# Attention's first batch reordered, and the last chunks of a combination weighed and stored by tiles

## The diff under test

In attention's opening, the values' projection of batch 0 is cut into its two halves, with a pair of scores between them, and every later pair of scores stands one projection earlier in TensorE's order; VectorE's order of reductions follows. The four DMAs that place the high part of batch 1's keys are issued by ScalarE in place of SyncE. In the combination, the last chunk's shared output goes by tile into banks of its own, with a semaphore count for each tile; VectorE adds and SyncE stores it tile by tile. VectorE weighs chunk 14 before it adds the outputs of chunk 13, and weighs chunk 15 after the outputs of chunk 14. For the last chunk GpSimd's second pair of gathers waits for the same count as its first.

```diff
@@ -1701,7 +1701,8 @@
             for i in range(1, R):
                 attn.place_minus(sync, kt[i], minus_placed)
             place_q(1)
-            place_k(1)
+            sync.wait_ge(k_lo_done, 2)
+            attn.place(sync, k_split, K_PARTS, "lo", kt[1], k_placed[1])
             load(3)
             place_maxima(0)
             place_k(2)
@@ -1813,6 +1814,8 @@
             keep_values(0)
             split_q(1)
             split_k(1)
+            act.wait_ge(k_hi_done, 2)
+            attn.place(act, k_split, K_PARTS, "hi", kt[1], k_placed[1])
             keep_values(1)
             split_zt(2)
             max_rows(0)
@@ -1927,16 +1930,15 @@
                 dve.sem_inc(done, 1)
             maxima(0, 0)
             split_zt(1)
-            maxima(0, 1)
-            maxima(0, 2)
+            for p in range(1, 4):
+                maxima(0, p)
             split_q(1)
-            maxima(0, 3)
+            maxima(0, 4)
             split_k(1)
-            maxima(0, 4)
-            maxima(0, 5)
+            for p in range(5, 7):
+                maxima(0, p)
             split_zt(2)
-            for p in range(6, PAIRS):
-                maxima(0, p)
+            maxima(0, 7)
             split_max(0)
             for p in range(LEAD - PAIRS):
                 maxima(1, p)
@@ -2008,14 +2010,15 @@
                                           (zt_hi[:, c, :], zt_lo[:, c, :]), c == 0, c == 1)
                 mm.then_inc(q_done, 1)
 
-            def project_v(n):
+            def project_v(n, some=range(J)):
                 pe.wait_ge(q_lo_done, n + 1)
-                for j in range(J):
+                for j in some:
                     cols = slice(j * P, (j + 1) * P)
                     for c in range(2):
                         mm = three_passes(pe, even_bank(n)[:, j, :], (ct_hi[:, c, cols], ct_lo[:, c, cols]),
                                           (w_hi[:, c, 2 * D:3 * D], w_lo[:, c, 2 * D:3 * D]), c == 0, c == 1)
-                mm.then_inc(v_done, 1)
+                if some.stop == J:
+                    mm.then_inc(v_done, 1)
 
             def scores(n, p):
                 u = n % R
@@ -2127,16 +2130,17 @@
             scores(0, 0)
             transpose_z(1)
             scores(0, 1)
-            project_v(0)
+            project_v(0, range(1))
             scores(0, 2)
+            project_v(0, range(1, J))
+            scores(0, 3)
             project_q(1)
-            scores(0, 3)
+            scores(0, 4)
             project_k(1)
-            scores(0, 4)
+            scores(0, 5)
             project_v(1)
-            scores(0, 5)
+            scores(0, 6)
             transpose_z(2)
-            scores(0, 6)
             scores(0, 7)
             project_k(2)
             turn_max(0)
@@ -3090,6 +3094,7 @@
     HR, GR = 4, 4
     RR = 4
     HEAD = 3
+    LAST = CHUNKS - 1
 
     def sem(name):
         return sem_of("c_" + name)
@@ -3104,6 +3109,8 @@
     x_stored, prob_done = sem("x_stored"), sem("prob_done")
     hid_done, gelu_hi, gelu_full, gelu_lo = sem("hid_done"), sem("gelu_hi"), sem("gelu_full"), sem("gelu_lo")
     y_done, weighed, x_added = sem("y_done"), sem("weighed"), sem("x_added")
+    last_done, last_added = sem("last_done"), sem("last_added")
+    y_last = [y[LAST % 2][:, 0, :]] + [hid[t][:, 0:D] for t in range(1, T)]
     out_tiles = out.rearrange("b (j p) d -> p (b j) d", p=P)
 
     def on_sync(sync):
@@ -3116,6 +3123,10 @@
         def store(n):
             sync.wait_ge(x_added, n + 1)
             sync.dma_start(out_tiles[:, T * n:T * (n + 1), :], x_all[:, T * n:T * (n + 1), :]).then_inc(x_stored, 16)
+
+        def store_last(t):
+            sync.wait_ge(last_added, t + 1)
+            sync.dma_start(out_tiles[:, T * LAST + t, :], x_all[:, T * LAST + t, :]).then_inc(x_stored, 16)
 
         sync.wait_ge(experts.y_done, S.PAIR_TILES)
         for n in range(HEAD, HEAD + 2):
@@ -3125,8 +3136,9 @@
                 load(n + 2)
             if n >= 1:
                 store(n - 1)
-        store(CHUNKS - 1)
-        sync.wait_ge(x_stored, 16 * CHUNKS)
+        for t in range(T):
+            store_last(t)
+        sync.wait_ge(x_stored, 16 * (CHUNKS - 1 + T))
 
     def on_gpsimd(pool):
         for u in range(2):
@@ -3134,7 +3146,7 @@
         for n in range(CHUNKS):
             after(pool, weighed, T * TOP * (n - RR + 1))
             for t in range(T):
-                after(pool, gelu_hi, KF * n + (KF // T) * t - 1)
+                after(pool, gelu_hi, KF * n + (KF // T) * (t if n < LAST else 0) - 1)
                 for k in range(TOP):
                     pool.indirect_dma_start(rows[n % RR][:, t * TOP + k, :], None, y_rows,
                                             bass.IndirectOffsetOnAxis(ap=M.pos[:, T * n + t, k:k + 1], axis=0)).then_inc(gathered[n % RR], 16)
@@ -3170,15 +3182,25 @@
                 dve.wait_ge(gelu_full, n * KF + m + 1)
                 dve.tensor_tensor(g_lo[n % 2][:, m, :], g_full[:, m % GR, :], g_hi[n % 2][:, m, :], ALU.subtract).then_inc(gelu_lo, 1)
 
+        def weigh_one(n, k, t):
+            dve.wait_ge(gathered[n % RR], 16 * T * TOP * (n // RR + 1))
+            if k > 0:
+                dve.wait_ge(weighed, T * (TOP * n + k))
+            xs = x_all[:, T * n + t, :]
+            dve.scalar_tensor_tensor(out=xs, in0=rows[n % RR][:, t * TOP + k, :], scalar=M.prob[:, T * n + t, k:k + 1], in1=xs,
+                                     op0=ALU.mult, op1=ALU.add).then_inc(weighed, 1)
+
         def weigh(n):
-            dve.wait_ge(gathered[n % RR], 16 * T * TOP * (n // RR + 1))
             for k in range(TOP):
-                if k > 0:
-                    dve.wait_ge(weighed, T * (TOP * n + k))
                 for t in range(T):
-                    xs = x_all[:, T * n + t, :]
-                    dve.scalar_tensor_tensor(out=xs, in0=rows[n % RR][:, t * TOP + k, :], scalar=M.prob[:, T * n + t, k:k + 1], in1=xs,
-                                             op0=ALU.mult, op1=ALU.add).then_inc(weighed, 1)
+                    weigh_one(n, k, t)
+
+        def outputs_last(t):
+            dve.wait_ge(weighed, T * TOP * CHUNKS)
+            dve.wait_ge(last_done, t + 1)
+            xs = x_all[:, T * LAST + t, :]
+            dve.scalar_tensor_tensor(out=xs, in0=y_last[t], scalar=M.half_tanh[:, 0:1], in1=xs, op0=ALU.mult,
+                                     op1=ALU.add).then_inc(last_added, 1)
 
         def outputs(n):
             dve.wait_ge(weighed, T * TOP * (n + 1))
@@ -3187,14 +3209,19 @@
             dve.scalar_tensor_tensor(out=xs, in0=y[n % 2], scalar=M.half_tanh[:, 0:1], in1=xs, op0=ALU.mult,
                                      op1=ALU.add).then_inc(x_added, 1)
 
-        for n in range(CHUNKS + 1):
-            if n < CHUNKS:
-                hidden(n)
+        for n in range(CHUNKS):
+            hidden(n)
             if n == 0:
                 probabilities()
+            if 1 <= n < LAST:
+                weigh(n - 1)
+            if n == LAST - 1:
+                weigh(n)
             if n >= 1:
-                weigh(n - 1)
                 outputs(n - 1)
+        weigh(LAST)
+        for t in range(T):
+            outputs_last(t)
 
     def on_tensor(pe):
         def hidden(n, u, tokens):
@@ -3212,11 +3239,14 @@
             after(pe, x_added, n - 1)
             for t in range(T):
                 cols = slice(t * P, (t + 1) * P)
-                out_y = y[u][:, t, :]
+                out_y = y_last[t] if n == LAST else y[u][:, t, :]
                 for m in range(KF):
                     mm = three_passes(pe, out_y, (g_hi[u][:, m, cols], g_lo[u][:, m, cols]),
                                       (w2_hi[:, m, :], w2_lo[:, m, :]), m == 0, m == KF - 1)
-            mm.then_inc(y_done, 1)
+                if n == LAST:
+                    mm.then_inc(last_done, 1)
+            if n < LAST:
+                mm.then_inc(y_done, 1)
 
         pe.wait_ge(experts.last_lo, 1)
         hidden(0, 0, kept[0])
```

## The program it belongs to

```python
# attention: x is normalised, ctx gives keys and values, 16 heads of 16
q = query @ Wq; kv = key_value @ Wkv; k, v = kv[..., :H], kv[..., H:]
scores = jnp.einsum('bhsd,bhtd->bhst', q * scale, k)
probs = jax.nn.softmax(scores, axis=-1)
y = jnp.einsum('bhst,bhtd->bhsd', probs, v); out = y @ Wc
...
# mixture: 8 experts, the best 2 of each token, and 2 shared ones
moe_out = jnp.einsum('ne,end->nd', comb, y)
return (shared_out + moe_out)          # x = x + tanh(g) * this
```

## Where the time went without the edit

| | |
|---|---|
| median of 3 runs | 1164.19 us (1163.86 to 1167.85) |
| the profiled execution, its own time | 1170.03 us |
| its span | 1168.4 us |
| PE busy | 1088.0 us (93%) |
| DVE busy | 872.9 us (75%) |
| ACT busy | 698.0 us (60%) |
| POOL busy | 439.9 us (38%) |
| mean granted TensorE clock | 0.953 |

### Its profile

The page is one execution under the profiler, slowest core; times in us unless marked ns, Lnnn a source line. Parts: engine busy times, 40 slices in busy tenths (PEclk is TensorE's granted clock), DMA queues, the critical chain, the costliest instruction groups (busy, mean ns, idle before and its releaser), DMA issues. The chain is left out here.

```text
span 1168.4 us, 28150 instructions
## 1 busy us (share of the span) xinstructions
PE 1088.0 (93%) x9246; PEld 936.8 (80%) x9247; DVE 872.9 (75%) x1983; ACT 698.0 (60%) x1583; POOL 439.9 (38%) x571
## 2 busy tenths in 40 slices
PE   6479998999998899999999879999899999999998
PEld 4256666989887677777776549999899999999998
DVE  7588997766676688888888729877656676676676
ACT  3478996465572476676766545456555565556553
POOL 4257884631212011101012002777433233232775
PEclk9778999999998699999999898989899999999999
DMA  9545651000005454645444006887455545555675
GB/s 317 175 175 207 219 180 55 1 1 0 0 1 102 93 132 86 125 89 106 104 93 92 21 5 240 288 300 262 163 191 171 179 159 174 171 178 167 203 252 166
DMA packets 98879, 164.81 MB, mean 141 GB/s; under 512 B 12124, under 2 KB 73404, under 8 KB 96604
## 3 DMA queue, kind: packets, MB, share of 16 engines
q1 hardware_dynamic: 89260, 137.02, 39.6%
q0 software_dynamic: 9104, 26.49, 6.8%
q10 hardware_dynamic: 416, 0.04, 0.0%
HBM read 103.76 MB, written 33.69 MB: 118 GB/s over the span
## 5 line engine op out<-in xcount | busy, mean ns | idle before, releaser
L1878 DVE TENSOR_REDUCE c_mx<-d_bank 128x2 f32<-128x512 f32 x256 | 164.4, 686 | 22.9 <-PE d_bank L2030 22.7
L1793 ACT ACTIVATE c_probs<-c_t 128x512 f32<-128x512 f32 x248 | 134.7, 598 | 27.6 <-PE c_t L2056 26.6
L2979 ACT ACTIVATE d_g_full<-d_bank,d_e_bias 128x256 f32<-128x256 f32 x156 | 77.7, 498 | 102.7 <-PE d_bank L34 102.6
L32 PE MATMUL d_bank<-de_zt_hi,d_e_hi 128*128 128x256 f32 x312 | 91.8, 294 | 2.6 <-DVE de_zt_lo L2889 2.6
L1726 POOL CAST c_ct_hi<-c_c_raw 128x512 fp32r<-128x512 f32 x15 | 9.2, 610 | 214.7 <-PE c_misc L34 214.7
L33 PE MATMUL d_bank<-de_zt_lo,d_e_hi 128*128 128x256 f32 x312 | 88.5, 284 | 0.0
L34 PE MATMUL d_bank<-d_w_hi,d_g_lo 128*128 x312 | 88.2, 283 | 0.0
L33 PE MATMUL d_bank<-d_w_lo,d_g_hi 128*128 x312 | 88.2, 283 | 0.0
L32 PE MATMUL d_bank<-d_w_hi,d_g_hi 128*128 x312 | 88.1, 283 | 0.0
L34 PE MATMUL d_bank<-de_zt_hi,d_e_lo 128*128 128x256 f32 x312 | 87.9, 282 | 0.0
L3139 POOL DMA_INDIRECT d_w_lo<-d_y_rows,d_pos x64 | 65.1, 1017 | 36.1 <-DMA d_y_rows<-de_ys 16.9
(11 more groups left out here) (428 smaller groups left out, 3791.1 us busy)
## 6 DMA issues: line engine op xcount, KB each, us to landing
d_e_raw<-in_w SPq DMA_DIRECT2D x39, 514.0 KB, 3.7
a_mb<-a_maxima SPq DMA_DIRECT2D x15, 1024.0 KB, 7.2
d_w_hi<-d_zt_kept SPq DMA_DIRECT2D x26, 512.0 KB, 4.4
d_y_rows<-de_ys SPq DMA_DIRECT2D x39, 256.0 KB, 2.1
d_z_in<-d_z_rows POOLq DMA_DIRECT2D x37, 256.0 KB, 4.0
c_kt<-c_k_hi SPq DMA_DIRECT2D x64, 128.0 KB, 3.1
c_qt<-c_q_hi SPq DMA_DIRECT2D x64, 128.0 KB, 3.7
d_zt_kept<-d_w_hi SPq DMA_DIRECT2D x20, 256.0 KB, 2.8
```

The costliest lines, as they stand in the source:

```text
L32: tensor.matmul(out, lhs_hi, rhs_hi, start=start, stop=False)
L1793: act.activation(probs[h % PR][:], t_bank(n, p, k), ACT.Exp).then_inc(exp_done, 1)
L1878: dve.tensor_reduce(mx[n % 2][:, :, k, p:p + 1], s_ps[h % SB], AX.X, ALU.max).then_inc(max_done, 1)
L2979: act.activation(g_full[:, m, :], hid[m][:, 0:TOK], ACT.Gelu, bias=bias[u][:, m:m + 1]).then_inc(gelu_full, 1)
```

## A guess before measuring

It took a TensorE-VectorE loop to pace attention's start and the last gather's landing to hold the end. From 1164.2 us it took 0.6 us for attention and 0.2 us for the end: about 1163.4 us, range 1159.5 to 1166.5.

## On the chip

Run time stayed within half a per cent, up by 0.30%.

Over 34 executions of each kernel, the changed one takes 1168.25 us (1163.2 to 1172.82) and the one before 1165.48 us (1161.23 to 1167.89): ratio 1.0030, 95% interval 1.0020 to 1.0039. It is slower: the ratio stands for 3.5 us, the medians are 2.8 us apart. A gain of 0.8 us was forecast, and the time lies above the forecast range. In the comparisons of the experiments, two executions of the kernel before that ran in a slow state (1465.71 and 1688.45 us, granted clock 0.65 and 0.56) are left out.

A forecast was written before the change was run, and what follows sets the result against it.

The forecast's parts named there:

- The loop between TensorE and VectorE sets the pace: Attention's start: each pair of heads needs a score bank VectorE must first reduce; TensorE waits 1.32 us for the reductions.
- queries and keys about 0.5 us later: Attention's start: splitting the projection puts batch 1's queries and keys about 0.5 us later.
- 0.6 us won: Attention's start: the gain there, carried through attention, was put at about 0.6 us.
- The maxima come 0.5 to 0.7 us earlier: Attention's start: net of ScalarE's four issues delaying the next split of tokens, maxima some 0.5 to 0.7 us earlier.
- the 1.46 us wait: Attention's start: VectorE's wait behind the values' projection; splitting the projection was to take most of it away.
- Two queues share one pipe, the moved placement gains little: Placement of batch 1's keys: little gain, because the DMA engines are 82% busy over the 10 us after 378 us.
- 0.2 us of gain for the halved output and store: Kernel's end: two half outputs and two 128 KB stores replace a 0.75 us output and one store, gaining 0.2 us.
- The detour of weighing chunk 14 early: Combination: VectorE waits for a gather landing near 1156.5 us; this fits in the slack before the last landing, 1162.2 us.
- The strongest way to slower: After 378 us: TensorE's lowered clock shifts to where TensorE limits; half of some 12 us lost, giving 1170 us.
- The 1.32 us pause: Attention's start: TensorE's wait for VectorE's reductions; removing it could spare a slow-clock stretch and give 1158 us.

## Looking back

### Why the prediction was wrong

**The main cause** of the loss (1168.25 us against 1165.48 us, where 1163.4 us was forecast) is the new order of scores and projections in attention's opening. Alone, with nothing else of the change, it makes the kernel slower by 0.29% (interval 0.07 to 0.51%), as much as the whole change (0.30%, 0.20 to 0.39%). ScalarE's placement alone measured +0.07% (-0.13 to 0.28%), the combination's part alone +0.05% (-0.17 to 0.26%). With the order put back and the rest kept, +0.17% (0.02 to 0.32%) stays. Taken together, the five kernels with another order than before's are 3.0 us slower than before (standard error 0.4), the three with the old order and ScalarE's placement or the combination's part or both 1.2 us (0.5). So the order is the largest part and not the only candidate. A kernel with a neutral edit was not timed, so some of the 1.2 us could belong to any edit.

**"The loop between TensorE and VectorE sets the pace."** This is the step that failed. The opening has two chains that meet at the first shifted scores: batch 0's maxima, through their rows' copy, and batch 1's queries and keys, through the twelve DMAs of 128 KB that place them in the scores' layout, because two pairs of batch 1's scores stand ahead of the shifted ones. Before the change the shifted scores start behind those pairs, 21.60 us after attention's first scores, with no wait shown for the maxima's rows. The forecast priced the first chain and booked the second, "queries and keys about 0.5 us later", as something that eats part of a gain. But before the change TensorE already stands still 1.28 us in front of batch 1's first scores (1.78 us in the other trace of the same attention code), so maxima that come earlier win nothing there, and a delay of the second chain lengthens the pause. With the order alone changed the maxima came 0.3 to 0.8 us earlier, and the pause was 3.14 us.

The size of 0.5 us was about right. The changed kernel issues the queries 9.17 us after attention's start, where 8.10 us stand in the trace of before; but there the clock had risen 1 us sooner, and the three other traces with the old order and no projection moved have 8.51 to 8.56 us. What they then took did not shrink: with SyncE's placement the first scores of batch 1 start 11.1 to 11.8 us after the first issue of its queries in every trace (11.25 us before the change), with ScalarE's 12.0 to 12.3 us (12.01 us in the changed kernel). So the scores moved from 19.35 to 21.18 us (19.78 us in the other trace of the old code), TensorE's pause before them grew from 1.28 to 3.24 us, and the first shifted scores moved from 21.60 and 21.93 us to 23.33 us: 1.4 to 1.7 us lost there instead of 0.6 us won.

**"The maxima come 0.5 to 0.7 us earlier."** They came 0.6 us later: the last operation on them ends 17.49 us after attention's start against 16.88 us. The new order by itself did what was forecast: with the order alone changed it ends at 16.54 us, 0.3 and 0.8 us before the two traces of the old code (16.88 and 17.34 us), although the 1.46 us wait only became waits of 0.51 and 0.61 us. ScalarE's four issues (2.76 us) turned the sign: the split of tokens behind them brings a new wait of 0.75 us. The forecast named this delay and took it for a part of the gain; it is at least as large as the gain (17.49 against 16.54 us). And in the trace of the order alone the early maxima were worth nothing, since the keys came last.

**"Two queues share one pipe, the moved placement gains little."** Right on the pipe, wrong on the sign in the traces: the low part of the keys took 7.0 us to land instead of 4.0 us, as they now run beside the high part that ScalarE issues and beside the load of batch 3, issued 1.5 us sooner counted from attention's first scores. No run separates these two. The Trainium skill, in "DMA: Bandwidth & Descriptors", section "Issuing engines are not separate DMA queues", says that DMAs of several engines end up on the same 16 DMA engines and interleave, and that only the issuing time is saved. The trace agrees that a second queue adds no throughput: the DMA share is 0.84 in the 10 us after 378 us, against 0.82 before. It shows beyond that a loss by order: the scores stand 0.8 us further from the queries' first issue. In time this placement alone is not told from nothing (+0.07%).

**The combination: no gain.** The last gather's issue, landing and four weighings still end the kernel; from that issue to the span's end it is 9.3 us against 9.1 us before, and 9.1 to 9.3 us in the seven traces with that stage unchanged. The forecast counted 0.2 us of gain for the halved output and store; the two half outputs take 0.88 us where the whole one took 0.75 us. The detour of weighing chunk 14 early was hidden, as said: VectorE waited 2.66 us and TensorE 1.39 us, both before the last landing at 1161.0 us.

**The sizes don't close.** The order alone moves the first shifted scores by only 0.3 to 0.7 us against two traces of the old order (22.27 against 21.60 and 21.93 us), yet 2.5 us (medians) to 3.4 us (ratio) are lost. With ScalarE's placement alone they move by 1.0 to 1.3 us (22.94 us), and the kernel measures +0.07% (-0.13 to 0.28%). So the delay read at this place doesn't rank the kernels by their times. Three more things are measured around this:

- Earlier is no better than later. With batch 1's projections one pair of scores earlier than before the change, its queries are in time but batch 0's maxima are late; the shifted scores start at 22.76 us and the kernel lost 0.30% (0.15 to 0.44%). With two more pairs ahead of them it lost 0.43% (0.27 to 0.59%).
- The clock. Over the 54 timed executions of the five kernels with another order, the mean granted clock is 0.0016 lower than in the 73 of before beside them (standard error 0.0005), and the time 3.0 us longer (0.4). Within a kernel, time falls by 5.5 us for 0.01 of clock. So about 0.9 us go with the clock, and 2.1 us (0.3) stay at equal clock; this is a comparison of averages, and which of clock and time moves the other is not shown.
- Lateness itself is 0.3 to 4.4 us at the first shifted scores, depending on the order, and the traces show no sign that it is taken up again: from batch 1's first scores to attention's last sum it is 306.4 to 308.6 us in eight of the ten traces, the one with the latest scores (23.85 us) among them at 307.2 us. The other two are 310.7 us (before) and 303.7 us (the whole change with the order put back).

Shown is that each of the other orders that were timed costs, and, in one trace each, which of the two chains each delays. Why the order alone, and the split of the values' projection alone (+0.20%, 0.06 to 0.33%, first shifted scores at 22.43 us), lose about 2 us more than their delay stays open; one trace of each kernel is too little against a spread of several microseconds.

**The strongest way to slower** named the clock and 1170 us. The clock is lower on average, but about 0.9 us go with it, where some 6 us were named. The 1.32 us pause that was to be spared came back as a longer one, 3.24 us.

**The base.** The forecast started from the median of three executions, 1164.19 us; over 34 it is 1165.48 us. That is 1.3 of the 4.9 us between 1163.4 and 1168.25 us. The range reached 1166.5 us and allowed too little for a second chain.

### What to carry to other kernels

Where an opening has been filled by hand, find every chain that ends at its exit and how long each takes: a wait in one of them is worth nothing if another, such as the transfers that a later batch needs, ends at the same moment or later. Give the chain in front of which the engine already stands still the first look. A piece of work moved ahead of the producer of transfers delays all of them; here, with the DMA engines 82 to 84% busy, a second issuing queue brought none of it back. Before reading a loss of 0.3% from two traces, take a trace of unchanged code twice: here the same attention code took 330.1 and 327.5 us.

### What the runs showed of the hardware

TensorE's clock falls to 1.2 GHz around attention's start in all ten traces (from 2.0 us before its first scores to 1.0 us after them) and once or twice more within the next 24 us, but how long it stays there differs from execution to execution with the same code. In the trace of before the second stretch began 15.5 us after attention's first scores and lasted about 20 us; in the kernel with only the combination changed it began at 17.0 us and lasted about 10 us. Over the same 12 us, 23 to 35 us after attention's first scores, the granted clock was 0.50 of full in the one and 0.84 in the other.

Four issues of a placement from ScalarE took 2.76 us of it (0.67 us median), a little longer than on SyncE (0.60 us each), and the activation behind them started 2.84 us later than the engine was free.
